# Loading the next pass's values: two chunks during h2, six issued one per tile of w3

### What does this kernel compute?

```python
def ffn(x, w1_w, w1_s, w2_w, w2_s, h1_w, h1_s, h2_w, h2_s, w3_w, w3_s):
    tlin = lambda x, w, s: jnp.einsum('bsi,oi->bso', x, w) * s
    h = silu(tlin(x, w1_w, w1_s)) * tlin(x, w2_w, w2_s)     # 1024 -> 4096
    h = gelu(tlin(h, h1_w, h1_s))                           # 4096 -> 4096
    h = gelu(tlin(h, h2_w, h2_s))                           # 4096 -> 4096
    return tlin(h, w3_w, w3_s)                              # 4096 -> 1024
x = x + attention(layernorm(x)) + ffn(layernorm(x), ...)    # x: 4 x 4096 x 1024
```

### What was edited?

Chunks 6 and 7 of the next pass are issued at the start of h2, once h1 has ended. Chunks 0 to 5 are issued one before each of the first six tiles of w3, each when the matmuls put on TensorE's queue before it have ended. The first two passes are touched; the third has no next one.

```diff
         cur = sums(0)
         pieces(cur, 5)
+        if p < 2:
+            load_h(p + 1, [6, 7], t_h1)
         for j in range(16):
             u1, u2 = use_of[p, 1, 2 * j], use_of[p, 1, 2 * j + 1]
...
         ACT.wait(t_h2)
         for k in range(3):
             load_acc(8 * p + k)
-        if p < 2:
-            load_h(p + 1, range(8), t_h2)
 
         for i in range(8):
             u = use_of[p, 2, i]
             W = SLOT[uses[u][3]]
+            if p < 2 and i < 6:
+                load_h(p + 1, [i], (PE.sem, PE.n))
             pp = n_p[0] % 4
```

### Where does the old version spend its time?

The page is one execution under the profiler, slowest core; times in us unless marked ns, Lnnn a source line. Parts: engine busy times, 40 slices in busy tenths (PEclk is TensorE's granted clock), DMA queues, the critical chain, the costliest instruction groups (busy, mean ns, idle before and its releaser), DMA issues.

```text
span 3109.4 us, 47964 instructions; the slowest of 8 cores (3091.0 to 3109.4 us)
## 1 busy us (share of the span) xinstructions
PE 2992.0 (96%) x18432; PEld 1714.6 (55%) x18432; DVE 1042.9 (34%) x1767; ACT 1083.7 (35%) x1868; POOL 188.5 (6%) x324
## 2 busy tenths in 40 slices
PE   5999999999999999999999879999999799999998
PEld 2543333333333356666666556666666466666665
DVE  4523453454545331103453110015552110035441
ACT  2538778778778622111111011121110021121110
POOL 1210000000000000000000000000000000000000
PEclk9999999999999999999999989999999899999999
DMA  7414332333335576666667876648668965666676
GB/s 171 116 35 80 62 62 69 68 65 68 62 71 94 107 146 110 116 114 113 124 130 145 202 146 112 117 85 148 125 134 161 213 119 110 119 112 128 126 132 157
DMA packets 103758, 355.54 MB, mean 114 GB/s; under 512 B 18416, under 2 KB 49264, under 8 KB 75888
## 3 DMA queue, kind: packets, MB, share of 16 engines
q0 software_dynamic: 46560, 268.45, 49.1%
q1 hardware_dynamic: 42384, 56.74, 6.0%
q10 hardware_dynamic: 14592, 27.27, 3.4%
HBM read 587.30 MB, written 33.55 MB: 200 GB/s over the span
## 4 chain that ended last, share of the span: by engine, by line
PE 85%; DMA 13%; DVE 1%; issue 0%; ACTq 0%; ACT 0%; POOL 0%; DVEq 0%; POOLq 0%; SPq 0%
PE PS L731 27%; PE PS L805 25%; PE PS L186 21%; DMA out<-UO 7%; PE PS L612 7%; PE PS L588 5%; DMA XO<-xT 3%; DMA Wv<-Wv 1%; DMA h_d<-HO 1%; DMA xin<-xk 1%; ACTq L75 0%; PE PS L324 0%; DVE UO L926 0%; DVE UO L922 0%; DVE st L299 0%
## 5 line engine op out<-in xcount | busy, mean ns | idle before, releaser
L600 ACT ACTIVATE eT<-PS,p 128x512 bf16<-128x512 f32 x972 | 590.6, 690 | 96.8 <-PE PS L588 96.7
L731 PE MATMUL PS<-HP,WC 128*128 128x342 bf16 (+1 forms) x3840 | 563.2, 309 | 21.7 <-DVE UO L926 20.6
L186 PE MATMUL PS<-XN,W 128*128 128x512 bf16 x2048 | 565.0, 381 | 8.0 <-DVE HO L473 7.5
L731 PEld LDWEIGHTS PS<-HP,WC 128*128 128x128 bf16 x3840 | 375.1, 98 | 206.6 <-issue 22.8
L741 ACT ACTIVATE G<-PS,cv 128x684 f32<-128x684 f32 (+1 forms) x96 | 79.4, 829 | 907.8 <-PE PS L731 644.3
L731 PE MATMUL PS<-HP,WE 128*128 128x342 bf16 (+1 forms) x2304 | 341.0, 311 | 9.6 <-DVE UO L926 9.6
L805 PE MATMUL PS<-At,BS 128*128 128x342 bf16 (+1 forms) x2304 | 345.0, 308 | 0.0
L186 PEld LDWEIGHTS PS<-XN,W 128*128 128x128 bf16 x2048 | 180.2, 98 | 282.9 <-issue 100.1
L834 ACT ACTIVATE HQ<-Rc,cv 128x342 bf16<-128x342 f32 (+1 forms) x192 | 111.4, 580 | 600.4 <-DVE Rc L827 600.4
L612 PE MATMUL PS<-eT,V 128*128 128x512 bf16 x972 | 296.8, 380 | 0.0
L731 PEld LDWEIGHTS PS<-HP,WE 128*128 128x128 bf16 x2304 | 225.9, 98 | 122.1 <-issue 10.3
(11 more groups left out here) (87 smaller groups left out, 2302.7 us busy)
## 6 DMA issues: line engine op xcount, KB each, us to landing
WC<-h2sl POOLq DMA_DIRECT2D x72, 1024.0 KB, 9.7
WC<-h1sl POOLq DMA_DIRECT2D x60, 1024.0 KB, 8.8
WE<-h1sl POOLq DMA_DIRECT2D x36, 1024.0 KB, 8.7
W<-w POOLq DMA_DIRECT2D x64, 512.0 KB, 5.6
WF<-h2sl POOLq DMA_DIRECT2D x24, 1024.0 KB, 13.6
WC<-w3sl POOLq DMA_DIRECT2D x18, 1024.0 KB, 13.1
xin<-xk SPq DMA_DIRECT2D x32, 512.0 KB, 5.9
HP<-h_d SPq DMA_DIRECT2D x16, 684.0 KB, 12.6
```

The lines of the kernel that those rows point to most:

```text
L186: f = lambda e, l=l, r=r, i=i: e.matmul(o, l, r, start=(i == 0), stop=(i == last))
L600: t = bank_free[bank] = ACT.do(lambda e, bank=bank, slot=slot, h=h: e.activation(eT[slot][:, :], BK[bank], AF.Exp, bias=p2[:, h * 32 + kt: ...
L731: f = lambda e, o=o, W=W, c=c, t=t, n=n: e.matmul(o, W[:, c, :], HP[:, c, t * n:(t + 1) * n], start=(c == 0), stop=(c == 31))
```

### How fast was the old version?

| what | value |
| --- | --- |
| time, median of 3 runs | 3136.84 us (3123.9, 3136.84, 3479.9) |
| the profiled execution: its own time, its span | 3110.92 us, 3109.4 us |
| spans of the eight cores in it | 3091.0 to 3109.4 us |
| TensorE busy | 2992.0 us, 96% |
| VectorE busy, ScalarE busy | 34%, 35% |
| DMA share and granted clock, 1691 to 1706 us (w3 of the first pass begins) | 0.90, 1.00 |
| the same, 1722 to 1753 us | 0.89, 0.94 |
| the same, 1753 to 1778 us | 0.83, 0.86 |
| the same, 1778 to 1808 us (h1 of the second pass) | 1.00, 0.91 |
| TensorE busy for the 64 matmuls of one w3 tile: second pass, tile that waited 0.88 us | 9.44 us |
| the same for two tiles that waited 3.78 and 4.56 us (first pass) | 11.12 us, 11.85 us |

### What did the forecast say?

Between passes TensorE idles for the vector addition, paced by landings of small transfers on ACT's queue. A gain of 15 to 17 us at each of two passes, about 33 us, gave 3137 - 33 = 3104 us, range 3075 to 3138 us.

### Did it help?

The edit hardly moved the run time (-0.41%).

| | before | after |
| --- | --- | --- |
| time, median of 8 runs each on one chip | 3131.22 us | 3116.39 us |
| after : before | | 0.9959, 95% interval 0.9942 to 0.9975 |
| profiled execution, span of the slowest core | 3109.4 us | 3114.3 us |
| spans of the eight cores in it | 3091.0 to 3109.4 us | 3090.6 to 3114.3 us |

The ratio and its interval compare undisturbed runs alone. The change saves 0.41%, or 3131.22 x 0.0041 = 12.8 us. The two profiled spans do not show it, because a single execution scatters by some microseconds, also ahead of the change: the first h1 begins 1125.2 us after the start before and 1129.2 us after, as means of the cores. So the stages are compared over all eight cores. The next table is worked out from each core's timeline. A stage runs from its first matmul to the first of the next stage, and the values are means over the cores.

A forecast was written before the change was run, and what follows sets the result against it.

The forecast's parts named there:

- the first store: First result store of w3, after h2: landing time to fall from 30.7 to about 18 us at each of two passes.
- The first load by some 3 us: First accumulator load after h2, 28.0 us before: to fall by some 3 us at each of two passes.
- The ceiling: Most the change could gain between passes: 49.6 us of TensorE idle time plus about 10 us for clock-slowed tiles.
- The 27.7 us store: A later store on ACT's queue, behind the weights of the next h1: part of its collision may also go.
- The named danger: Chunk 5, issued about 47 us into w3, lands at 104 us; h1 stalls 24 us per pass, giving 3185 us; held unlikely.

### Why was the prediction wrong?

The prediction said 3104 us, a gain of 33 us. Measured were 3116.4 us and a gain of 12.8 us (interval 7.8 to 18.2 us). The direction and the place were right; the size was not.

The main cause of the measured gain is that two of the eight value chunks left the stretch after h2, in which the DMA engines are busy nearly all the time (share 0.83 to 1.00). With those two moved and the other six still issued in one burst, the time was 0.9959 of before, the same as with the whole change. With the chunks spaced out and none moved it was 1.0008 (0.9991 to 1.0025). Chunks that landed too late for h1 cost that kernel an estimated 0.0017; without them it would still be near 0.999.

- The step that failed is the first store: "I expect the first store to fall from 30.7 to about 18 us", the store being the first that w3 makes of its results. On the slowest core it took 30.5 us, and as a mean of the cores 31.4 us after 32.3 us. The only row near 18 us was the 15.7 us of the last pass. But that pass loads no chunks at all, while the change leaves six of eight in place. Nor does the absence of the chunks give 18 us: with none loaded, the store took 22.6 us. In the last pass it was issued later, 30.7 us after the start of w3 and not 22.9 us, and landed at the same time (45.2 against 45.5 us). So the duration of one store misleads, and its landing counted from the start of w3 is what to compare. Leaving out all chunks brought the landing of the first store from 62.9 to 45.5 us after the start of w3; moving two brought it to 56.5 us; spacing them out without moving any brought it to 62.2 us. (This is the first pass; in the second it moved less, from 52.5 to 50.2 us with the change.)
- The sum could have been made from the trace of before. The eight chunks held the DMA engines for 17.8 us of the first 63 us of w3, which is 2.2 us each. Two chunks in each of two passes are 4 x 2.2 = 8.9 us. The kernel without chunks gives the same price: 36.2 us for 16 of them, 2.3 us each. The 8.9 us stand against the 11.5 us that w3 lost in the stages, and against a gain of 9.4 us (0.0030 of 3118.62) for the kernel with the two chunks in mid h2, where h2 is not delayed. With the 4.7 us that the change itself put into h2 taken off, the sum would be 4.2 us, and 12.8 us (7.8 to 18.2) were measured. So the price gives the order of size, about a quarter of the predicted 33 us, and not the last few microseconds. The prediction noted that the DMA engines were nearly full (0.83 to 1.00) and that six chunks stay, and then did not draw the conclusion.
- "The first load by some 3 us" was right in kind: on the slowest core it fell from 27.97 to 22.69 us. The first store, which waits for that load, was issued 30.6 us after the start of w3 before and 25.0 us after. Spacing alone brought 26.6 us, and the store then took longer by nearly as much (35.6 us after 32.3 us).
- The ceiling, 49.6 us of idle time and 10 us for tiles slowed by the clock, would need every wait to go, but not every wait hangs on the chunks. With no chunks loaded at all, the kernel gained 36.2 us and still idled 16.3 us on the mean of the cores. No run took away the rest of the traffic, the weights and the accumulators, so what those waits hang on was argued and not shown.
- The 27.7 us store behind the weights of h1 was to be relieved in part. It was not: a like wait reappeared at another transfer on the queue (22.0 us at a load), and h1 was no shorter. Issuing one of the three weights that start together there a tile later left the time at 0.9960 of before.
- A cost was missed. Two chunks at the start of h2 delay the weights that are loaded there at the same moment into slot F0, and h2 grew by 2.5 and 2.2 us. The trace of before could have told it: the DMA share was 0.93 in the first 33 us of h2, and 0.66 in the middle. With the chunks placed in mid h2 it was back at 263.2 us, but the whole time did not improve (0.9970 of before), so this cost is shown in the stage and not in the whole time.
- The named danger, a late chunk that stalls h1, did not occur in the change. No matmul on any core waited for a chunk, and on the slowest core the slowest landing after issue fell from 56.9 to 40.4 us. But the danger is real: with all eight chunks spaced out and none moved, the last three were issued before the sixth tile, one landed 104.5 us after the start of w3, and h1 of the third pass stalled for 5.2 us on the mean of the cores. With two chunks fewer there, the change had its last landing at 79.7 us and stayed clear of it.

The Trainium skill, page "DMA: Bandwidth & Descriptors", section "Issuing engines are not separate DMA queues", says that transfers started by the scalar, sync and gpsimd engines end up on the same 16 DMA engines and interleave there. The runs agree: the chunks go over SP's queue and the stores over ACT's, and taking the chunks away moved the first store's landing by 17.4 us.

One thing besides the backlog counts: ACT's queue waited for the landing of the store just issued before it issued anything else. With the accumulator loads issued one tile later, so that it waits for the store before that one, the change came to 0.9918 of before (0.9905 to 0.9931), which doubles its gain without a byte less. How the gain splits between more overlap of stores and earlier free banks was not separated.

### What carries over to other kernels?

Where the DMA share is near 1 over a whole stretch, sum the DMA time of what must land in it, queue by queue, and price a change by the DMA time that it takes out of the stretch. Here another spacing of the same loads only moved the wait from one transfer to the next. What did help without a byte less was to let a queue go on without the landing of the store that it had just issued, so look for such waits in a queue apart from the bytes. A neighbouring stage gives a landing time only for its own traffic, so scale from it by the bytes that are really removed, and count landings from the start of the stage. And look at where moved transfers go: a stage with DMA time to spare in its middle (share 0.66) can have none at its start (0.93), where a weight is wanted at once.

### What did the runs show of the hardware?

- A store of 342 KB took 32.3 us on the mean of the cores while weights and eight chunks were under way, 45.5 - 22.9 = 22.6 us with no chunks in the same place, and 14.5 us in the last pass, where it was issued later. Counted from the start of w3 it landed at 62.9, 45.5 and 45.2 us.
- The granted clock in the timeline above: tiles of 64 matmuls took 9.44 us (the higher level, 2.4 GHz) after waits of 1.72 and 3.38 us, and 11.62 us after a wait of 14.63 us. The stretch around that wait had a mean granted clock of 0.74 (columns: stretch, its length, busy time of PE, PEld, DVE, ACT and POOL, granted clock, DMA share, GB/s):

```profile
1754.00:1778.00 24.00, 18.89 (x128) 12.36 (x128) 3.93 (x5) 0.00 (x0) 1.07 (x3) 1.00 0.82 176
1778.00:1803.00 25.00, 9.77 (x66) 6.41 (x67) 2.15 (x3) 0.00 (x0) 1.76 (x4) 0.74 0.96 166
```

In the kernel before, two tiles had taken 11.12 and 11.85 us after waits of 3.78 and 4.56 us. So of these waits those of 3.78, 4.56 and 14.63 us cost their own length and 1.7, 2.4 and 2.2 us more in the tile behind them, and those of 1.72 and 3.38 us their own length alone.
